# Fused vision-tower layer: first convolution on plain floats, set-up products spread over the second pair of rows, batch-norm scale on ScalarE, router bias on VectorE, and a new order of the work on each engine

## The chip, the cores and the metric

The kernel runs on one core of one Trainium2 chip. The metric is the device time in microseconds (us). Times of before: 876.38, 876.56 and 876.68 us, median 876.56 us.

## The reference, cut to what matters

`x` is (8, 64, 56, 56) float32. Each token sees its 3x3 neighbourhood `t` (576 numbers):

```python
h1 = relu(t @ W1 + b1);  s = sigmoid(h1 @ W2 + b2);  h = (t * s) @ W3 + b3      # token mixer
h = h + linear_recurrence(layernorm(h))      # 128 complex states over the 3136 tokens, output C x + D u
x = layernorm(h)
w = softmax(mean_over_batch(x) @ Wr + br)    # router, 8 experts
z = relu(bn1(x @ W1e + b1e)); z = relu(bn2(z @ W2e + b2e)); h = h + sum_e w_e * (z @ Woe + boe)
```

`bn` scales a column by `g / sqrt(v + eps)` and shifts it.

## The kernel before, in words

The image is worked off in 28 steps of two rows (448 tokens over the batch; channels of the even row in partitions 0 to 63, of the odd row in 64 to 127). Five pairs are in flight: in iteration `it` the kernel does the convolution of pair `c = it`, the gates and the mixing of `a = it-1`, first layer norm and recurrence inputs of `b = it-2`, recurrence output and second norm of `y = it-3`, router and experts of `dd = it-4`, the store of `f = it-5`. `drive` runs iterations 0 to 5 written out (`filling`), 6 to 25 in a loop (20 iterations), 26 to 32 written out (`draining`). Each engine has its own queue, its order written by hand in three lists, for filling, loop and draining; engines meet by semaphores. There is no scheduler.

On PE, accuracy of float32 comes for the convolution, the gates and one mixing product from splitting each operand in a high and a low part (`_hi`, `_lo`, type fp32r) and adding three products; the low parts are made on POOL (`split_x`, `conv_out_low`, `last_gated_low`). The other products are float32. Names that the steps use:

- PE: `gate_pair`, `gate_last` (`w_gate`), `conv_taps` (`w_conv`), `conv_outer` (`w_convC`), `mix_product` (`w_mixA`, `w_mixB`), `own_tokens` (`w_lag`), `states_to_output` (`w_st`), `weights_turn` (transpose of `wtok`), `weights_spread`, `l1_pair`, `l2_pair`, `l3` (`w_l1`, `w_l2`, `w_l3`, shown as `w_l`), `chunk_inputs` (`w_in`), `logits` (`w_rt`, and `br_row` for the bias). Banks 0 to 3 of PSUM rotate through gates, `l1` and `l2`; `conv_taps` and `own_tokens` share bank 5.
- DVE: `gating` (`gated<-gate`), `expert` (`z<-bank,nc2col,wbs`), `chunk_scan` (`z<-decay,u`), `state_rotation` (`n_cos`, `n_sin`), `softmax_max` (`lmax`, `lsub`), up to `weights_low` (`wtok`), `finish` (`fin`).
- POOL: `chunk_sums` (`u`), `output_states` (`xst`), `split_x`. ACT: `tanh` (`gate`), `hidden` (`z<-bank,c1col`), `conv_out` (`h1`).

One-time work: the weights of the recurrence (`g_in`, `w_lag`, `w_in`, `w_st`, `rot`) on DVE and PE, and the batch-norm factors, which are laid on the diagonals of 8 matrices (`adiag`), spread by two products with ones and multiplied into `w_l1` and `w_l2` (`expert_factors`).

## Time and profile before

| | |
|---|---|
| median of 3 runs | 876.56 us |
| profiled execution | 876.82 us, span 874.8 us |
| busy: PE, DVE, ACT, POOL | 830.6, 699.8, 458.7, 350.8 us |
| one iteration of the loop | 28.91 us, 20 of them, from 152.95 to 731.2 us |
| chain that ended last | 86% PE, 8% DVE |

A row of the profile names the line, engine and operation, what it writes `<-` what it reads, the shape, and how many. PE's rows overlap: the distance from one start to the next is what a product costs.

### The profile page before, as it was taken

How to read it: one execution, taken by the hardware profiler on the slowest of the kernel's cores; microseconds unless marked ns; L12 is line 12 of the kernel's file. 1: busy time of each engine (PE TensorE's matmuls, PEld its weight loads, DVE VectorE, ACT ScalarE, POOL GpSimd, SP SyncE). 2: the span in 40 equal slices, each digit the busy share in tenths (PEclk: the TensorE clock that was granted, in tenths of full speed). 3: DMA queues.
4: the chain of work that ended last, by engine and by line, in shares of the span. 5: the costliest groups of instructions: out<-in, count | busy, mean ns of one | idle time of the engine just before them, and what ended most of it. 6: DMA issues, size and time to landing. Idle time of an engine off the chain costs nothing.

```text
span 874.8 us, 20408 instructions
## 1 busy us (share of the span) xinstructions
PE 830.6 (95%) x6593; PEld 489.4 (56%) x6593; DVE 699.8 (80%) x1477; ACT 458.7 (52%) x891; POOL 350.8 (40%) x346
## 2 busy tenths in 40 slices
PE   2778899999999999999999999999999999999986
PEld 1545555665566556655665565555665565655542
DVE  6598887888788878887788778877887787878973
ACT  4344554656465646564555465555555555555433
POOL 4244444334433443344334433443344433433320
PEclk9799999999999999999999999999999999999999
DMA  6312112210221022202220222022201220100000
GB/s 133 79 22 46 30 32 53 54 35 19 52 52 37 15 52 52 44 8 52 52 47 12 46 52 52 11 42 52 52 12 40 52 52 11 45 10 12 12 12 21
DMA packets 131417, 34.21 MB, mean 39 GB/s; under 512 B 124559, under 2 KB 131255, under 8 KB 131383
## 3 DMA queue, kind: packets, MB, share of 16 engines
q1 hardware_dynamic: 129318, 33.18, 17.9%
q10 hardware_dynamic: 2064, 0.60, 0.4%
q8 instruction: 19, 0.31, 0.1%
q14 instruction: 16, 0.12, 0.0%
HBM read 27.33 MB, written 6.42 MB: 39 GB/s over the span
## 4 chain that ended last, share of the span: by engine, by line
PE 86%; DVE 8%; issue 2%; POOL 1%; ACT 1%; ACTq 1%; DMA 0%; DVEq 0%; POOLq 0%
PE bank L1361 78%; PE bank L1473 4%; PE bank L1481 3%; DVE gated L1109 2%; PE bank L1500 1%; PE bank L1532 1%; ACT gate L698 1%; DVE z L1025 0%; DVE w_st L997 0%; POOL rstd L539 0%; DVE z L1206 0%; ACTq L620 0%; DMA w_convC<-in_L_tok_W_dram 0%; DVE hsum L1068 0%; DVE ssum L1077 0%
## 5 line engine op out<-in xcount | busy, mean ns | idle before, releaser
L698 ACT ACTIVATE gate<-bank,b2col 128x448 f32<-128x448 f32 x252 | 146.1, 636 | 149.3 <-PE bank L1361 137.7
L752 ACT ACTIVATE z<-bank,c1col 128x448 f32<-128x448 f32 x224 | 129.2, 638 | 131.5 <-PE bank L1361 131.5
L1361 PE MATMUL bank<-z,w_l 64*64 64x448 f32 (+1 forms) x1344 | 192.2, 552 | 2.2 <-DVE z L1188 1.6
L1188 DVE SCALAR_TENSOR_TENSOR z<-bank,nc2col,wbs 128x448 f32<-128x448 f32 x224 | 140.7, 677 | 43.4 <-PE bank L1361 43.3
L1361 PEld LDWEIGHTS bank<-z,w_l 64*64 64x64 f32 (+1 forms) x1344 | 56.6, 133 | 88.2 <-issue 71.9
L1361 PE MATMUL bank<-xn,w_l 64*64 64x448 f32 x896 | 102.5, 545 | 0.9 <-ACT z L752 0.6
L1109 DVE SCALAR_TENSOR_TENSOR gated<-gate,xa 128x448 f32<-128x448 f32 x162 | 98.5, 631 | 2.8 <-ACT gate L698 2.4
L533 POOL TENSOR_TENSOR rstd<-varr,halfpow 112x8 f32<-112x8 f32 x28 | 47.4, 1694 | 119.2 <-DVE varr L1084 119.2
L1361 PE MATMUL bank<-gated,w_mixA 128*64 128x448 f32 x448 | 95.2, 545 | 0.0
L546 POOL TENSOR_TENSOR h2c<-h,csts 128x448 f32<-128x448 f32 x28 | 32.0, 1142 | 142.4 <-ACT csts L723 142.4
L1361 PE MATMUL bank<-h_hi,w_gate_hi 64*128 64x448 f32 (+1 forms) x252 | 58.6, 418 | 4.8 <-ACT gate L698 4.5
L567 POOL TENSOR_TENSOR xst<-n_cos,n_sin 128x224 f32<-128x224 f32 x28 | 25.6, 913 | 88.2 <-DVE n_sin L1214 88.2
L1361 PEld LDWEIGHTS bank<-gated,w_mixA 128*64 128x64 f32 x448 | 30.2, 137 | 54.8 <-issue 53.0
L1068 DVE TENSOR_REDUCE hsum<-bank 112x8 f32<-112x512 f32 x56 | 38.3, 683 | 26.0 <-PE bank L1473 26.0
L1361 PEld LDWEIGHTS bank<-xn,w_l 64*64 64x64 f32 x896 | 31.2, 132 | 42.0 <-issue 36.6
L539 POOL TENSOR_TENSOR rstd<-varr,halfpow 112x8 f32<-112x8 f32 x28 | 46.1, 1648 | 21.0 <-DVE varr L1084 18.8
L1361 PE MATMUL bank<-h_hi,w_gate_lo 64*128 64x448 f32 (+1 forms) x252 | 52.5, 369 | 0.0
L1361 PE MATMUL bank<-h_lo,w_gate_hi 64*128 64x448 f32 (+1 forms) x252 | 52.3, 365 | 0.0
L560 POOL TENSOR_TENSOR u<-m_cos,m_sin 128x224 f32<-128x224 f32 x28 | 18.6, 664 | 83.8 <-DVE m_sin L1199 83.8
L1361 PEld LDWEIGHTS bank<-xn,w_in 128*128 128x128 f32 x224 | 40.1, 189 | 20.5 <-issue 18.3
L1361 PE MATMUL bank<-xn,w_in 128*128 128x224 f32 x224 | 49.9, 366 | 1.8 <-ACT xn L667 1.8
L1361 PE MATMUL bank<-xst,w_st 128*64 128x112 f32 x896 | 48.3, 258 | 0.0
(225 smaller groups left out, 1613.6 us busy)
## 6 DMA issues: line engine op xcount, KB each, us to landing
out_dram<-ostage SPq DMA_DIRECT2D x56, 112.0 KB
xa<-in_x_dram SPq DMA_DIRECT2D x54, 112.0 KB, 2.9
xc<-in_x_dram SPq DMA_DIRECT2D x52, 112.0 KB, 2.8
xc<-in_x_dram SPq DMA_DIRECT2D x52, 110.0 KB, 2.8
xb<-in_x_dram SPq DMA_DIRECT2D x52, 110.0 KB, 2.8
z<-in_x_dram SPq DMA_DIRECT2D x4, 112.0 KB, 3.1
z<-in_x_dram SPq DMA_DIRECT2D x4, 110.0 KB, 3.2
w2raw<-in_L_tok_W_dram ACTq DMA_DIRECT2D x2, 144.0 KB, 3.1
```

Of the source, the lines that this page charges most:

```text
L533: nc.gpsimd.tensor_tensor(rstd[:, 0, :], varr[:, 0, :], halfpow[:], ALU.pow).then_inc(rstd_ready[0], 1)
L539: nc.gpsimd.tensor_tensor(rstd[:, 1, :], varr[:, 1, :], halfpow[:], ALU.pow).then_inc(rstd_ready[1], 1)
L546: nc.gpsimd.tensor_tensor(h2c[:].rearrange("p (b w) -> p b w", b=NB), h2[:, q, :].rearrange("p (b w) -> p b w", b=NB), middle(csts[:], 1, NB),
L567: nc.gpsimd.tensor_tensor(xst[:, 0:NB], n_cos[:, 0:NB], n_sin[:, NB:], ALU.subtract).then_inc(st_ready, 1)
L698: nc.scalar.activation(gate[:, k % 4, :], g, ACT.Tanh, bias=b2col[:, k:k + 1], scale=0.5)\
L752: nc.scalar.activation(z1[:, k, :], g, ACT.Relu, bias=c1col[:, k // 2:k // 2 + 1])\
L1068: V.tensor_reduce(hsum[:, ln, :], ht, AX_X, ALU.add).then_inc(hsum_ready[ln], 1)
L1109: V.scalar_tensor_tensor(gated[:, k, :].rearrange("p (b w) -> p b w", b=NB), gate[:, k % 4, :].rearrange("p (b w) -> p b w", b=NB), 1.0, g ...
L1188: V.scalar_tensor_tensor(z2[:, k, :].rearrange("p (b x) -> p b x", b=NB), g.rearrange("p (b x) -> p b x", b=NB), nc2col[:, k % 2, k // 2:k ...
L1361: return nc.tensor.matmul(dst, lhsT, rhs, start=start, stop=stop, skip_group_check=True)
L1473: ins = nc.tensor.transpose(bank[B_T][0:BJ, 128 * t:128 * t + 128], src(t), ident)
L1481: ins = nc.tensor.transpose(bank[B_M][:, BJ * t:BJ * t + BJ], xnt[:, ln, 128 * t:128 * t + 128], ident[0:BJ, 0:BJ])
```

## The change

1. **Pair 0's convolution** multiplies the float32 weights and rows directly (4 products in place of 12), so pair 0 is no longer split on DVE, ACT and POOL. Twelve products of ones (128x64) into an unused part of bank 0 are issued ahead of everything on PE.
2. **Recurrence weights**: the block `recurrence_weights` ahead of iteration 1 falls into `lag_products` (at the head of iteration 1) and two `input_turns`, later in iteration 1, in other banks; DVE's copies and tables go to iterations 1 and 2.
3. **Batch norm 1**: its scale is no longer multiplied into `w_l1`, but given to `hidden` as a per-partition scale. Four diagonals, one 512-column product and one multiplication by 512 columns fall away.
4. **Router bias**: the bias product in `logits` goes; DVE adds `br_all` to the logits (`lgb`), one small instruction more in each `softmax_max`.
5. **Order**: all three lists of all four compute engines are rewritten.

```diff
+            pe.wait_ge(pads_zeroed, FILLS)
+            for _ in range(12):
+                nc.tensor.matmul(bank[0][:, TOK:512], onesq[:], onesq[:, 0:512 - TOK], start=True, stop=True,
...
-                        mm(bank[B_M][0:WW, 0:16], fsum[:], w_rt[:], True, False)
-                        mm(bank[B_M][0:WW, 0:16], ones_row[:, 0:WW], br_row[:].rearrange("p r e -> p (r e)"), False, True)\
-                            .then_inc(rt_done, 1)
+                        mm(bank[B_M][0:WW, 0:16], fsum[:], w_rt[:]).then_inc(rt_done, 1)
...
-                        nc.scalar.activation(z1[:, k, :], g, ACT.Relu, bias=c1col[:, k // 2:k // 2 + 1])\
+                        nc.scalar.activation(z1[:, k, :], g, ACT.Relu, bias=c1col[:, k // 2:k // 2 + 1],
+                                             scale=acol[:, 0, k // 2:k // 2 + 1])\
                             .then_inc(z1_ready, 1)
...
-                        V.tensor_reduce(lmax[:], lg, AX_X, ALU.max).then_inc(lmax_ready, 1)
+                        V.tensor_tensor(lgb[:], lg, br_all[:], ALU.add).then_inc(lgb_ready, 1)
+                        after(dve, lgb_ready, dd)
+                        V.tensor_reduce(lmax[:], lgb[:], AX_X, ALU.max).then_inc(lmax_ready, 1)
...
-                for k in range(2 * NQ):
-                    V.tensor_scalar(adiag[:, k, :], ident, acol[:, k // NQ, k % NQ:k % NQ + 1], None, ALU.mult)
+                for k in range(NQ):
+                    V.tensor_scalar(adiag[:, k, :], ident, acol[:, 1, k:k + 1], None, ALU.mult)
...
+                        if isinstance(it, int) and it == 0:
+                            pe.wait_ge(pads_zeroed, FILLS)
+                            pe.wait_ge(conv_in, 16 * loads["conv"])
+                            rows, outer, _ = x_tiles(0, 0)
+                            mm(bank[B_FY][:, 0:TOK], w_conv[:, 3, :], outer, True, False)
+                            for k in range(3):
+                                mm(bank[B_FY][:, 0:TOK], w_conv[:, k, :], rows[:, :, k:k + WW], False, False)
+                            return
...
+            def input_turns(cc):
+
+                if cc == 1:
+                    pe.wait_ge(lag_copied, 1)
```

On PE in the loop, from the last gate product (`gate_last`) on, before:

```order
L1361 MATMUL bank0<-h1_lo,w_gate_hi 128x448
L1361 MATMUL bank5<-xc,w_convC 64x448 x2
...
L1361 MATMUL bank4<-gated,w_mixA 64x448 x2
L1361 MATMUL bank5<-xn1,w_lag 64x112 x12
L1361 MATMUL bank5<-xst,w_st 64x112 x16
L1532 MATMUL bank7<-consts,wtok 32x128
...
L1361 MATMUL bank1<-xn2,w_l1 64x448 x2
```

and the same place in the changed kernel:

```order
L1385 MATMUL bank1<-h1_lo,w_gate_hi 128x448
L1568 MATMUL bank7<-consts,wtok 32x128
...
L1385 MATMUL bank2<-xn2,w_l1 64x448 x2
...
L1385 MATMUL bank5<-xc,w_convC 64x448 x2
...
L1385 MATMUL bank4<-gated,w_mixA 64x448 x3
...
L1385 MATMUL bank5<-xn1,w_lag 64x112 x12
L1385 MATMUL bank5<-xst,w_st 64x112 x16
...
L1385 MATMUL bank7<-wmask,ehalf_r 128x448
```

The transpose of the router weights (`wtok`) moved ahead of the convolution's outer taps, the mixing and the recurrence output; six of the mixing products now stand ahead of `w_lag`, and no longer any between `l1` and `l2`.

On DVE in the loop, from the scan to the router weights that this transpose waits for, before:

```order
L1206 SCALAR_TENSOR_TENSOR z<-decay,u 128x464
L1222 TENSOR_REDUCE fsum<-bank 128x56
L1231 TENSOR_TENSOR fin<-bank,h2c 128x448
...
L1214 TENSOR_TENSOR n_sin<-z,rot 128x448
...
L1109 SCALAR_TENSOR_TENSOR gated<-gate,xa 128x448
L1118 TENSOR_REDUCE lmax<-bank 56x2
L1120 TENSOR_TENSOR lsub<-bank,lmax 56x16
...
L1109 SCALAR_TENSOR_TENSOR gated<-gate,xb 128x448
L1149 TENSOR_TENSOR wtok<-wfull,wtok 56x16
```

and in the changed kernel:

```order
L1234 TENSOR_REDUCE fsum<-bank 128x56
...
L1218 SCALAR_TENSOR_TENSOR z<-decay,u 128x464
L1243 TENSOR_TENSOR fin<-bank,h2c 128x448
...
L1226 TENSOR_TENSOR n_sin<-z,rot 128x448
L1112 TENSOR_TENSOR lgb<-bank,br_all 56x16
L1114 TENSOR_REDUCE lmax<-lgb 56x2
L1116 TENSOR_TENSOR lsub<-lgb,lmax 56x16
...
L1103 SCALAR_TENSOR_TENSOR gated<-gate,xa 128x448
...
L1145 TENSOR_TENSOR wtok<-wfull,wtok 56x16
...
L1103 SCALAR_TENSOR_TENSOR gated<-gate,xc 128x448
```

The softmax now begins ahead of the first gating, with its input in SBUF, and `wtok` is finished behind six gatings instead of nine.

## Rows read from the trace of the kernel before

**Rows 1.** The page: busy time of the engines, and the chain that ended last.

```profile
PE 830.6 (95%) x6593; PEld 489.4 (56%) x6593; DVE 699.8 (80%) x1477; ACT 458.7 (52%) x891; POOL 350.8 (40%) x346
PE 86%; DVE 8%; issue 2%; POOL 1%; ACT 1%; ACTq 1%; DMA 0%; DVEq 0%; POOLq 0%
```

**Rows 2.** Stretches: length, busy PE, PEld, DVE, ACT, POOL; clock, DMA, GB/s.

```profile
200.00:400.00 200.00, 200.00 (x1620) 118.83 (x1616) 163.40 (x326) 109.67 (x213) 83.27 (x77) 1.00 0.18 38
```

**Rows 3.** The same for PE alone, at 70 us.

```profile
70.00:72.00 2.00, 2.00 (x5) 0.60 0.04 8
```

**Rows 4.** PE's timeline, one iteration of the loop: start, length, what.

```profile
413.14 0.47 PE L1361 MATMUL bank<-h_hi,w_gate_hi 64*128 64x448 f32 x2
413.45 0.38 PE L1361 MATMUL bank<-h_hi,w_gate_lo 64*128 64x448 f32 x2
413.65 0.37 PE L1361 MATMUL bank<-h_lo,w_gate_hi 64*128 64x448 f32 x2
...
414.57 0.28 PE L1361 MATMUL bank<-w_rt,fsum 128*56 128x16 f32 x2
414.77 0.27 PE L1361 MATMUL bank<-br_row,ones_row 1*56 1x16 f32 x2
414.98 0.70 PE L1473 MATMUL bank<-consts,h 128*112 128x128 f32 x4
...
420.77 0.97 PE L1361 MATMUL bank<-xc,w_convC 128*64 128x448 f32 x4
...
437.23 4.89 PE L1361 MATMUL bank<-z,w_l 64*64 64x448 f32 x32
442.05 0.47 PE L1361 MATMUL bank<-h_hi,w_gate_hi 64*128 64x448 f32 x2
```

**Rows 5.** DVE's timeline, loop; the last row is a scan of iteration 28.

```profile
411.80 1.42 DVE L1206 TENSOR_TENSOR_SCAN z<-decay,u 128x464 f32<-128x464 f32 x1
...
414.72 0.61 DVE L1214 TENSOR_TENSOR n_sin<-z,rot 128x448 f32<-128x448 f32 x1
415.25 0.61 DVE L1109 SCALAR_TENSOR_TENSOR gated<-gate,xa 128x448 f32<-128x448 f32 x1
415.79 0.16 DVE L1118 TENSOR_REDUCE lmax<-bank 56x2 f32<-56x16 f32 x1
415.98 0.17 DVE L1120 TENSOR_TENSOR lsub<-bank,lmax 56x16 f32<-56x16 f32 x1
...
814.29 1.11 DVE L1206 TENSOR_TENSOR_SCAN z<-decay,u 128x464 f32<-128x464 f32 x1
```

**Rows 6.** POOL's timeline over the same stretch of the loop.

```profile
411.10 1.14 POOL L524 TENSOR_TENSOR xb_lo<-xb,xb_hi 128x448 fp32r<-128x448 f32 x1
415.41 0.98 POOL L567 TENSOR_TENSOR xst<-n_cos,n_sin 128x224 f32<-128x224 f32 x1 [3.17 <-DVE n_sin L1214]
416.35 0.67 POOL L568 TENSOR_TENSOR xst<-n_cos,n_sin 128x224 f32<-128x224 f32 x1
```

**Rows 7.** ACT's timeline, loop: a plain copy, and two of `hidden`.

```profile
429.70 0.56 ACT L721 COPY wbs<-bank 128x448 f32<-128x448 f32 x1
...
430.76 1.19 ACT L752 ACTIVATE z<-bank,c1col 128x448 f32<-128x448 f32 x2
```

**Rows 8.** PE's timeline, start-up: lag products, iteration 2, factors, iteration 4.

```profile
27.59 1.08 PE L1361 MATMUL bank<-ct,g_in 128*128 128x64 f32 x4 [6.79 <-DVE ct L983]
...
46.62 0.47 PE L1361 MATMUL bank<-h_hi,w_gate_hi 64*128 64x448 f32 x2
...
70.11 3.55 PE L1361 MATMUL bank<-z,onesq 128*128 128x512 f32 x4
...
93.72 0.47 PE L1361 MATMUL bank<-h_hi,w_gate_hi 64*128 64x448 f32 x2
```

**Rows 9.** DVE's timeline, start-up: the eight diagonals (in `z`'s room).

```profile
63.33 3.43 DVE L1025 TENSOR_SCALAR z<-consts,acol 128x128 f32<-128x128 f32 x8
```

**Rows 10.** PE's timeline, iteration 29, the output of the recurrence.

```profile
818.22 1.37 PE L1361 MATMUL bank<-xn,w_lag 128*64 128x112 f32 x24 [0.45 <-ACT ostage L714]
```

More of the change, by code:

```diff
@@ L188, in build @@
         br_row = sb("br_row", [1, 2, NE])
+        br_all = sb("br_all", [WW, 2, NE])
+        lgb = sb("lgb", [WW, 2, NE])
         ones_row = sb("ones_row", [1, 128])
@@ L586, in body @@
                     second_power()
+                    split_x(it + 1, (q + 1) % 2)
+                    chunk_sums()
                     mix_weights_once()
[L588 to L589 removed]
                     output_states()
                 elif draining(it):
+                    first_power()
                     conv_out_low()
[L593 removed]
+                    mix_weights_once()
                     last_gated_low()
@@ L1433, in body, with lag_products_once, input_turns_once @@
                 r = (q + 1) % 2
+                def lag_products_once():
+                    if isinstance(it, int) and it == 1:
+                        lag_products()
+                def input_turns_once(cc):
+                    if isinstance(it, int) and it == 1:
+                        input_turns(cc)
                 def gate_pair(k):
@@ L1696, in body @@
                     mix_product(5)
-                    own_tokens()
                     mix_product(6)
                     mix_product(7)
-                    states_to_output()
-                    weights_turn()
-                    l1_pair(2)
-                    weights_spread()
-                    second_turn()
                     l2_pair(0)
                     l1_pair(4)
+                    first_turn_back()
                     mix_product(8)
-                    first_turn_back()
                     l2_pair(2)
@@ L1732, in body @@
                     gate_last()
+                    mix_product(0)
+                    input_turns_once(0)
+                    mix_product(1)
+                    conv_outer()
+                    l1_pair(0)
+                    l1_pair(2)
+                    own_tokens()
+                    mix_product(2)
+                    mix_product(3)
+                    mix_product(4)
+                    mix_product(5)
+                    states_to_output()
+                    mix_product(6)
+                    mix_product(7)
+                    weights_turn()
+                    second_turn()
+                    mix_product(8)
+                    weights_spread()
+                    l2_pair(0)
+                    l1_pair(4)
+                    first_turn_back()
+                    l2_pair(2)
+                    l1_pair(6)
+                    chunk_inputs()
+                    l2_pair(4)
+                    l2_pair(6)
+                    second_turn_back()
+                    l3(0)
+                    l3(1)
+                    l3(2)
+                    l3(3)
+                    l3(4)
+                    input_turns_once(1)
+                    l3(5)
+                    l3(6)
+                    l3(7)
+                else:
+                    gate_pair(0)
+                    gate_pair(2)
+                    logits()
+                    output_turn()
+                    first_turn()
+                    gate_pair(4)
+                    gate_pair(6)
+                    conv_taps()
+                    gate_last()
+                    weights_turn()
+                    l1_pair(0)
+                    lag_products_once()
+                    l1_pair(2)
                     conv_outer()
```

407 lines of the change are left out of this document (194 added, 213 removed).

## The prediction, made before the changed kernel ran

> **What bounds the kernel now.** I read the page first, then the stretches, then the timelines of one iteration. The page gives PE 830.6 of 874.8 us and a chain that runs through PE for 86% of the span [rows 1]. The stretch 200 to 400 shows why: PE is busy for all 200.00 us, DVE for 163.40, ACT for 109.67, POOL for 83.27, at granted clock 1.00 [rows 2]. So in the loop the time is PE's own work, and only two things count: what PE has to do, and whether the new order makes it wait. One iteration is 442.05 - 413.14 = 28.91 us [rows 4]. Counting back nine of them from 413.14, iteration 6 starts at 152.9, and twenty end at 731.1. In front of the loop stand 153 us in which the one-time work is done; behind it some 143 us, of which iterations 26 to 28 are full of PE work and the last four wait on DVE and ACT.
>
> **The loop, what PE saves.** The bias product takes 414.98 - 414.77 = 0.21 us, call it 0.20 [rows 4]. It is removed from each iteration. The order gives a little more. A product of a run comes 0.20 us after the one before (413.45 to 413.65), but 0.31 when it is the first after another tile shape (413.14 to 413.45): each change of shape costs about 0.10 [rows 4]. Counted through the lists, there are 20 such changes in an iteration now and 18 after; one of the two is the bias product itself, so the order saves 0.10. It is the group of mixing products between `l1` and `l2` that is gone. PE's work falls by 0.30, to 28.61 us. The Trainium skill (TensorEngine Tiling (Array Packing), Key Properties) says that a change of tiling mode drains TensorE; the trace agrees, at the 0.10 us just read.
>
> **The loop, what PE may wait for.** I laid the new lists over the durations of the rows. Most waits keep 0.2 to 0.8 us in hand (by my walk: `own_tokens` for `conv_out`, `l1_pair(6)` for `hidden(5)`, the second pair of `l1` for the last tanh, `l2_pair(2)` for the second expert). Two keep nearly nothing.
>
> The first is `weights_turn`, which moves from behind the recurrence output to right behind `gate_last`. Measured from the start of `l2_pair(4)`: PE gets there after 442.05 - 437.23 = 4.82, plus 420.77 - 413.14 = 7.63, less the 0.20 of the bias, 12.25 us [rows 4]. The DVE chain to the same point: first of the four experts at 1.1 (an estimate from the same pair of engines in my walk), four experts 2.38 (to the scan), `fsum` 0.51, the scan, three instructions of 0.53 (414.72 to 415.25) [rows 5], then `lgb`, `lmax`, `lsub` at 0.19 each (415.79 to 415.98) [rows 5], six gatings of 0.535 and five small ones of 0.19. Without the scan and without any wait on POOL this is 1.1 + 2.38 + 0.51 + 1.59 + 0.57 + 3.21 + 0.95 = 10.3, and with a scan between 0.95 and 1.45 it is 11.3 to 11.8: in time by 0.5 us or more.
>
> But DVE and POOL stand in each other's way. The scan of 411.80 takes 1.42 and ends at 413.22, 0.98 after POOL's `xb_lo` ends (411.10 + 1.14 = 412.24); the scan of iteration 28 takes 1.11 [rows 5, 6]. And `xst` takes 0.98 when DVE's gating of 415.25 is still running at its start, 0.67 when not [rows 5, 6]. Today `lsub` reads PSUM and passes beside the second `xst`. After, it reads `lgb` from SBUF and comes just when `xst` starts: it waits for the first `xst` (0.5), and the first gating behind it for the second (0.65 more, less what it would have used). That adds 0.85 to 0.95. In return the scan is freed: `split_x` now stands ahead of `chunk_sums` on POOL, so nothing of POOL runs beside it. The sum is 10.3 + 1.0 + 0.9 + 0.07 for the semaphore = 12.3, against 12.25. I take a wait of 0.1; the ends are 0 (no lock on so small an instruction) and 0.57 (the scan still blocked: 1.45 in place of 1.0). The Trainium skill (SBUF — State Buffer, Who interferes with whom) has the rule: a DVE instruction with two SBUF inputs contends with a GpSimd instruction that reads SBUF, and one with at most one such input does not. By it `lsub` changes sides with this edit; the trace agrees on the scan and on `xst`, and the rule is the ground of the third rival below.
>
> The second is `l2_pair(4)`, which waits for `expert(3)`, now behind `normalise(1)` and its power on POOL. By my walk both come at 23.8 to 23.9 us of the iteration. Ends 0 and 0.3; I take 0 on top, since it lies in the same hole.
>
> **ScalarE's scale** costs ACT something. A copy of 448 columns takes 0.56, `hidden` with its column of biases (1.19 + 0.07 overlap) / 2, about 0.63 [rows 7]: a column operand costs 0.07, and a second one I take at the same, 0.6 us in an iteration in which ACT is idle for 45% [rows 2]. Ends: 0, and twice that. It leaves `conv_out` ready just as `own_tokens` comes. The Trainium skill (ScalarE: Activation LUTs, What ACT_TABLE_LOAD costs) puts each such pointer at about 93 ns, which would be 0.74 us; with either the cover holds.
>
> So an iteration takes 28.61 + 0.10 = 28.7, a gain of 0.2: **-4.0 us** over twenty.
>
> **Start-up.** The early convolution buys next to nothing: PE sits idle for 6.79 us before the lag products, which wait for DVE [rows 8], and in the changed kernel still stand ahead of the first gates. DVE loses two blocked instructions early, but meets POOL's low parts later, which now run without a pause; I expect the lag products at 27 to 28, as today at 27.59. The twelve products of ones end as the constants arrive, some 14 us ahead of the lag products, and heat nothing that lasts; if they ran on, the transposes behind them would be late, with DVE's copies behind those, but nothing of that lies on the path before 27 us. In iteration 1 the convolution is moved ahead of gates 4 to 8, which delays their gatings by about 0.9, and `input_turns(1)` waits for a copy that DVE does behind the eighth gating; I expect iteration 2 at 48.0 in place of 46.62 [rows 8]. Then DVE is what counts up to the factors. It saves half of 3.43 = 1.7 on the diagonals [rows 9] and pays 1.4 lateness and some 1 us of locks by POOL: factors ready at about +0.7. PE then saves one of two products, half of 3.5, or 1.7 at the low clock (mean 0.60 in this stretch) [rows 3, 8]. Iteration 3 starts about 0.9 earlier, and with a shorter `expert_factors` (0.6) and less waiting for tanh iteration 4 starts at 92.0 in place of 93.72 [rows 8]: **-1.7**. Ends: -6 (no locks), +1. Iterations 4 and 5 take (152.95 - 93.72) / 2 = 29.6 each, 0.7 over the loop; the convolution ahead of gate 4 covers half of it, and the bias goes: **-1.1**.
>
> **Draining.** Iterations 26 to 28 save 0.2 each: **-0.6**. In 29 to 31 the second `l1` pair, which today covers DVE's answer to the weight transpose, is done earlier, in front of `own_tokens`, which waits for ACT anyway [rows 10]; then `weights_spread` waits openly for `wmask`, which DVE makes behind `h2` and a normalise. By my walk 0.3 to 0.5 in each of two: **+1.0**, with ends 0 and +2.
>
> **Sum.** Against the profiled 876.82: -4.0 - 1.7 - 1.1 - 0.6 + 1.0 = -6.4, 870.4. The median lies 0.26 lower, so 870.2, and I say 870.
>
> **Rivals.** With w for the wait in each iteration of the loop, the time is 868.2 + 20 w.
> (1) Nothing waits and start-up gives more: w = 0, start-up at -4 to -6: 862 to 866. For it: PE's work is certain, and DVE has 18% to spare. Against it: locks show in every stretch with POOL.
> (2) The order eats its own gain: w about 0.3 to 0.4, at `weights_turn` or at `l2_pair(4)`: 874 to 876. For it: both are within 0.1 of late.
> (3) Slower: the lock of `lsub` and the first gating by `xst`, with a scan that stays blocked, makes `wtok` late by 0.57 at `weights_turn`: 879.6. It decides from w = 0.5 on. For it: both locks stand in the trace [rows 5, 6]. Against it: `split_x` is now ahead of the scan.
> (4) Start-up goes wrong by the later `input_turns`: +3 there, 873.
>
> **How the numbers follow.** Forecast with its neighbours (866 to 873, case 4 in it) 0.50, (1) 0.20, (2) 0.15, (3) 0.15. About 0.2%, 1.75 us, is what a measurement of this kernel can tell from no change. Faster: 0.50 + 0.20 + half of (2), 0.78; slower: most of (3), 0.13; same: 0.09. The range takes in (1) nearly whole and most of (2): 862 to 876.5. The forecast's own is 866 to 873.
>
> **What would show it.** An iteration of the loop at 28.6 to 28.8; `weights_turn` starting within 0.15 us of the end of `gate_last`; `lsub` or the first gating longer than 0.5 and 0.61 beside `xst`; a scan of 1.0; `hidden` at 0.70 to 0.73; iteration 4 at 92. An iteration above 28.9, with PE's queue waiting for `wtok` or for `z`, would make the prediction wrong; so would a start-up that is shorter by more than 4 us.

## The result and the profile after

The changed kernel takes **874.17 us** (median of 7 runs, 872.40 to 874.96) against 876.56 (876.38 to 876.68): ratio 0.9968, 95% interval 0.9958 to 0.9978. It is faster by 2.4 us, where 6.4 had been forecast. The profiled execution took 874.96 us, with a span of 873.0 against 874.8.

First, where the 1.8 us between the two spans come from. PE's product of `w_rt` (the router product) is the mark of an iteration; in the loop it stands 1.42 to 1.43 us after the first gate of an iteration in both kernels.

| mark | before | after | difference | forecast |
|---|---|---|---|---|
| router product of iteration 6 (start-up) | 153.83 | 159.51 | **+5.7** | -2.8 |
| from there to iteration 26 (the loop) | 578.79 | 569.72 | **-9.1** | -4.0 |
| from there to the end (draining) | 142.18 | 143.77 | **+1.6** | +0.4 |

Behind the one small difference stand a loop worth twice what was forecast and a start-up of the wrong sign. The page, to be read against [rows 1]:

```profile
PE 827.6 (95%) x6557; PEld 484.4 (55%) x6557; DVE 680.1 (78%) x1500; ACT 468.1 (54%) x890; POOL 408.1 (47%) x344
PE 85%; DVE 6%; issue 3%; POOL 2%; ACTq 1%; DMA 1%; ACT 1%; SPq 1%; DVEq 0%; POOLq 0%
```

DVE did 19.7 us less and POOL 57 us more, with two instructions fewer. The stretch of [rows 2], after:

```profile
200.00:400.00 200.00, 200.00 (x1641) 117.66 (x1638) 159.15 (x336) 114.45 (x217) 102.69 (x78) 1.00 0.19 40
```

PE is still never idle in this stretch of the loop. Its timeline for the iteration that answers to [rows 4] (start, length, line, what):

```profile
414.49 0.47 PE L1385 MATMUL bank<-h_hi,w_gate_hi 64*128 64x448 f32 x2
...
415.91 0.28 PE L1385 MATMUL bank<-w_rt,fsum 128*56 128x16 f32 x2
416.12 0.70 PE L1536 MATMUL bank<-consts,fin 128*112 128x128 f32 x4
...
421.59 0.37 PE L1385 MATMUL bank<-h_lo,w_gate_hi 128*128 128x448 f32 x1
421.80 0.27 PE L1568 MATMUL bank<-consts,wtok 128*32 128x128 f32 x1
422.00 1.76 PE L1385 MATMUL bank<-xn,w_l 64*64 64x448 f32 x16
...
427.89 1.70 PE L1385 MATMUL bank<-xst,w_st 128*64 128x112 f32 x32
429.43 0.92 PE L1385 MATMUL bank<-gated,w_mixA 128*64 128x448 f32 x4
```

The turn of `wtok` starts 0.21 after the last gate product: no wait. The period is 28.48 (iterations 7 to 26, divided by 19), against 28.91. DVE and POOL in the same place, for [rows 5] and [rows 6]:

```profile
413.67 1.11 DVE L1218 TENSOR_TENSOR_SCAN z<-decay,u 128x464 f32<-128x464 f32 x1
...
416.68 0.47 DVE L1116 TENSOR_TENSOR lsub<-lgb,lmax 56x16 f32<-56x16 f32 x1
417.07 3.28 DVE L1103 SCALAR_TENSOR_TENSOR gated<-gate,xa 128x448 f32<-128x448 f32 x6
...
421.15 0.17 DVE L1145 TENSOR_TENSOR wtok<-wfull,wtok 56x16 f32<-56x16 f32 x1
```

```profile
416.45 0.67 POOL L571 TENSOR_TENSOR xst<-n_cos,n_sin 128x224 f32<-128x224 f32 x1 [3.52 <-DVE n_sin L1226]
417.08 3.81 POOL L572 TENSOR_TENSOR xst<-n_cos,n_sin 128x224 f32<-128x224 f32 x1
```

`lsub` takes 0.47 where it took 0.17, so it waits some 0.3 us beside the first `xst` (forecast: 0.5); but the six gatings behind it run at full speed (3.28 together, 0.54 from one start to the next) and it is POOL's second `xst` that stands still, 3.81 us in place of 0.67 [rows 6]. `wtok` is ready at 421.32, 0.48 before PE asks for it.

Start-up, for [rows 8] on PE and [rows 9] on DVE, and the row of the kernel before for the first of the factors' products:

```profile
69.35 0.61 PE L1361 MATMUL bank<-w_l,c2m 128*32 128x64 f32 x8 [2.47 <-DVE ehalf_r L1043]
```

In the changed kernel:

```profile
28.66 1.12 PE L1385 MATMUL bank<-ct,g_in 128*128 128x64 f32 x4 [9.98 <-DVE g_in L983]
...
48.81 0.52 PE L1385 MATMUL bank<-h_hi,w_gate_hi 64*128 64x448 f32 x2
...
74.88 1.03 PE L1385 MATMUL bank<-w_l,c2m 128*32 128x64 f32 x8 [7.11 <-DVE ehalf_r L1045]
...
76.49 2.08 PE L1385 MATMUL bank<-z,onesq 128*128 128x512 f32 x2
...
97.44 0.47 PE L1385 MATMUL bank<-h_hi,w_gate_hi 64*128 64x448 f32 x2
```

```profile
22.56 1.19 DVE L925 SCALAR_TENSOR_TENSOR stepper<-stepper,powers 128x1 f32<-128x1 f32 x1
23.79 1.06 DVE L919 TENSOR_SCALAR powers<-lam 128x6 f32<-128x6 f32 x1
...
41.85 1.16 DVE L1103 SCALAR_TENSOR_TENSOR gated<-gate,xa 128x448 f32<-128x448 f32 x2 [3.51 <-ACT gate L700]
...
49.16 0.20 DVE L1018 COPY pcol<-bank 128x40 f32<-128x40 f32 x1 [3.46 <-PE bank L1423]
...
60.67 0.69 DVE L1087 TENSOR_TENSOR xnt<-hcent,rstd 112x512 f32<-112x512 f32 x1 [1.54 <-POOL rstd L537]
```

```profile
22.59 1.16 POOL L526 TENSOR_TENSOR xa_lo<-xa,xa_hi 128x464 fp32r<-128x464 f32 x1
23.70 1.12 POOL L528 TENSOR_TENSOR xb_lo<-xb,xb_hi 128x448 fp32r<-128x448 f32 x1
```

Two tiny DVE instructions that take 0.2 elsewhere take 1.1 to 1.2 beside POOL's split; DVE then idles 3.51 for the fifth gate, 3.46 for the transposed norm columns and 1.54 for POOL (before: 2.15 for the ninth gate, and nothing for the other two). PE waits 7.11 for the factors, where it had waited 2.47, and begins them at 74.88 in place of 69.35, 5.5 later. Behind that point the two kernels need about the same time to iteration 6 (84.6 and 84.5 us).

### The profile page after: what moved, and what is told of

The parts are those of the page before. It is cut to its first block, busy times and chain, and to the rows that moved or that the text cites. A ratio compares the mean times of both kernels' runs of the same rounds, so it can differ in the third digit from the quotient of the medians.

```text
span 873.0 us, 20346 instructions
## 1 busy us (share of the span) xinstructions
PE 827.6 (95%) x6557; PEld 484.4 (55%) x6557; DVE 680.1 (78%) x1500; ACT 468.1 (54%) x890; POOL 408.1 (47%) x344
## 4 chain that ended last, share of the span: by engine, by line
PE 85%; DVE 6%; issue 3%; POOL 2%; ACTq 1%; DMA 1%; ACT 1%; SPq 1%; DVEq 0%; POOLq 0%
PE bank L1385 77%; PE bank L1511 3%; PE bank L1519 3%; PE bank L1536 2%; POOL rstd L537 1%; DVE gated L1103 1%; DMA xb<-in_x_dram 1%; DVE rot L968 0%; PE bank L1568 0%; DVE lam L922 0%; DVE stepper L925 0%; ACTq L623 0%; DMA w_convC<-in_L_tok_W_dram 0%; DVE powers L919 0%; DVE hcent L1064 0%
## 5 line engine op out<-in xcount | busy, mean ns | idle before, releaser
L700 ACT ACTIVATE gate<-bank,b2col 128x448 f32<-128x448 f32 x252 | 143.5, 634 | 182.7 <-PE bank L1385 182.2
L754 ACT ACTIVATE z<-bank,c1col,acol 128x448 f32<-128x448 f32 x224 | 154.5, 723 | 31.0 <-PE bank L1385 31.0
L537 POOL TENSOR_TENSOR rstd<-varr,halfpow 112x8 f32<-112x8 f32 x28 | 51.7, 1847 | 162.8 <-DVE varr L1078 162.8
L1103 DVE SCALAR_TENSOR_TENSOR gated<-gate,xa 128x448 f32<-128x448 f32 x162 | 89.9, 609 | 11.0 <-ACT gate L700 11.0
L572 POOL TENSOR_TENSOR xst<-n_cos,n_sin 128x224 f32<-128x224 f32 x28 | 89.5, 3195 | 0.0
L1071 DVE TENSOR_REDUCE ssum<-sq 112x8 f32<-112x512 f32 x56 | 38.1, 680 | 41.7 <-ACT sq L663 41.7
L557 POOL TENSOR_TENSOR gated_lo<-gated,gated_hi 128x448 fp32r<-128x448 f32 x28 | 31.8, 1136 | 80.8 <-ACT gated_hi L732 80.8
L571 POOL TENSOR_TENSOR xst<-n_cos,n_sin 128x224 f32<-128x224 f32 x28 | 18.7, 668 | 99.6 <-DVE n_sin L1226 99.6
L732 ACT CAST gated_hi<-gated 128x448 fp32r<-128x448 f32 x28 | 15.9, 569 | 79.3 <-DVE gated L1103 79.3
L1161 DVE TENSOR_TENSOR h<-bank,h 128x448 f32<-128x448 f32 x28 | 17.4, 623 | 50.8 <-PE bank L1385 50.7
L1385 PEld LDWEIGHTS bank<-xn,w_l 64*64 64x64 f32 x896 | 28.8, 132 | 50.7 <-issue 50.2
L543 POOL TENSOR_TENSOR rstd<-varr,halfpow 112x8 f32<-112x8 f32 x28 | 46.2, 1649 | 14.2 <-DVE varr L1078 14.1
```

The costliest lines, as they stand in the source:

```text
L537: nc.gpsimd.tensor_tensor(rstd[:, 0, :], varr[:, 0, :], halfpow[:], ALU.pow).then_inc(rstd_ready[0], 1)
L543: nc.gpsimd.tensor_tensor(rstd[:, 1, :], varr[:, 1, :], halfpow[:], ALU.pow).then_inc(rstd_ready[1], 1)
L557: nc.gpsimd.tensor_tensor(gated8_lo[:], gated[:, 8, :], gated8_hi[:].bitcast(F32), ALU.subtract)\
L572: nc.gpsimd.tensor_tensor(xst[:, NB:], n_cos[:, NB:], n_sin[:, 0:NB], ALU.add).then_inc(st_ready, 1)
L700: nc.scalar.activation(gate[:, k % 4, :], g, ACT.Tanh, bias=b2col[:, k:k + 1], scale=0.5)\
L754: nc.scalar.activation(z1[:, k, :], g, ACT.Relu, bias=c1col[:, k // 2:k // 2 + 1], scale=acol[:, 0, k // 2:k // 2 + 1])\
```

## The experiments

Seventeen more kernels were run. The results first; the columns are read from each one's profile, except median and interval (ratio to the kernel before, run on the same chip). "It. 6" is the router product of iteration 6, "29" the distance from iteration 29's to 30's, "drain" from iteration 26's to the end.

| run | it. 6 | period | drain | 29 | median | interval |
|---|---|---|---|---|---|---|
| before | 153.83 | 28.91 | 142.18 | 19.56 | 876.56 | |
| after | 159.51 | 28.48 | 143.77 | 21.78 | 874.17 | 0.9958-0.9978 |
| e1 new loop, bias, scale | 152.65 | 28.52 | 143.52 | 20.05 | 868.65 | 0.9895-0.9928 |
| e2 new loop order alone | 153.46 | 28.68 | 142.24 | 19.55 | 872.24 | 0.9941-0.9974 |
| e3 after, tables early | 157.96 | 28.47 | 142.42 | 20.51 | 871.64 | 0.9928-0.9966 |
| e4 after, old draining | 159.72 | 28.47 | 143.57 | 20.05 | 874.05 | 0.9963-0.9984 |
| e5 bias alone | 153.32 | 28.79 | 142.79 | 20.04 | 874.82 | 0.9971-0.9990 |
| e6 scale alone | 152.31 | 29.08 | 143.06 | 19.55 | 879.83 | 1.0024-1.0053 |
| e7 e1 + plain first pair | 151.04 | 28.48 | 143.63 | 20.05 | 866.82 | 0.9878-0.9911 |
| e8 e7 + new draining | 150.84 | 28.48 | 142.50 | 20.51 | 866.43 | 0.9872-0.9905 |
| e9 e8 + new filling order | 156.55 | 28.48 | 142.47 | 20.51 | 871.05 | 0.9927-0.9962 |
| e10 e8 + POOL's list only | 157.38 | 28.48 | 142.52 | 20.52 | 871.26 | 0.9917-0.9951 |
| e11 e8 + convolution ahead | 162.00 | 28.48 | 143.73 | 21.79 | 878.12 | 1.0006-1.0025 |
| e12 after, no idle products | 159.95 | 28.48 | 142.55 | 20.52 | 872.79 | 0.9937-0.9970 |
| e13 after, POOL once | 158.58 | 28.46 | 142.51 | 20.52 | 871.49 | 0.9920-0.9954 |
| e14 after, conv. once | 157.47 | 28.47 | 142.56 | 20.52 | 871.54 | 0.9927-0.9960 |
| e15 lag products behind gates | 157.22 | 28.47 | 143.85 | 21.79 | 872.98 | 0.9928-0.9967 |
| e16 the same, ahead of conv. | 152.49 | 28.47 | 142.44 | 20.51 | 868.66 | 0.9897-0.9931 |
| e17 input turns behind gates | 151.50 | 28.47 | 142.55 | 20.51 | 866.32 | 0.9869-0.9902 |

The new draining order shows iteration 29 at either 20.51 or 21.79. The stretches of the changed kernel and of e13 (busy PE, PEld, DVE, ACT, POOL, then the granted clock) tell why: in the former the clock is 0.92, part of it at the lower level, in the latter 1.00. So 1.3 us of the difference between two such profiles go with the clock. Whether an edit ahead of it sets this off was not tried.

```profile
811.00:833.00 22.00, 20.25 (x174) 10.95 (x171) 18.16 (x40) 8.62 (x16) 6.99 (x7) 0.92 0.04 12
```

```profile
810.00:831.00 21.00, 19.04 (x174) 10.45 (x171) 18.14 (x41) 8.61 (x16) 6.99 (x7) 1.00 0.04 12
```

**e1: the loop's new order, bias and scale, with the rest as before.**

```diff
 pe, loop:   gate_last()
-            conv_outer() ... states_to_output()
             weights_turn()
             l1_pair(0)
             l1_pair(2)
+            conv_outer() ... (and so on as in the change, on four engines)
```

> The kernel before with the changed kernel's order in the loop alone, its router bias on VectorE and its scale on ScalarE; start-up and draining keep their old order and the first pair its split convolution. Theory A (the loop's gain of 0.46 us an iteration is its own, and what start-up and draining lose comes from their new orders): iteration 4 begins at 92 to 94 us, a loop iteration takes 28.4 to 28.5, and the time is 866 to 868. Rival B (start-up loses by the moved bias and scale themselves, by later factors and later tanh): iteration 4 at 96 to 97 us and the time 870 to 872. Rival C (the loop's period depends on what enters it): period above 28.6 and the time above 870.

868.65 us, with a period of 28.52 and iteration 4's router product at 93.76: the loop's gain is its own, and start-up of the changed kernel loses by its order, its moved set-up work or the first pair. But draining stayed at 143.52 in its old order, which my theory did not expect.

**e2: the loop's order alone; e5: the bias alone; e6: the scale alone**, each in the kernel before. e2 is e1 without the lines of e5 and e6, whose cores are

```diff
e5
-                        mm(bank[B_M][0:WW, 0:16], ones_row[:, 0:WW], br_row[:]...)
+                        V.tensor_tensor(lgb[:], lg, br_all[:], ALU.add).then_inc(lgb_ready, 1)
e6
-                for k in range(2 * NQ):
+                for k in range(NQ):
...
+                                             scale=acol[:, 0, k // 2:k // 2 + 1])\
```

> The kernel before with nothing changed but the order of the loop on the four engines. My forecast's accounting (the order saves one change of tile shape, 0.10 us): period 28.8, time 874 to 875. Theory A2 (the order saves 0.25 and the bias product 0.20): period 28.65, time 871 to 872. Rival (the bias product was worth more than its 0.20, since it stood between two tile shapes and in front of DVE's chain; the order alone gives nothing): period 28.9, time 876 to 877.

> The kernel before with the router bias added on VectorE and nothing else changed. By the row of the product (0.20 us) the loop's period is 28.71 and the time 872 to 872.5. Rival (the saving seen between the order alone, 28.69, and order with bias and scale, 28.51, is the scale's or the combination's): period 28.9, time 876 to 877. Draining: if the 1.3 us that draining lost with bias and scale in the old order come from the bias (three more instructions' turn in VectorE's chain of the softmax), iterations 29 and 30 take 20.0 us here; if they come from the scale, 19.5.

> The kernel before with the first layer's scale applied on ScalarE (and w_l1 left unscaled) and nothing else changed. Loop: ScalarE is no bound, period 28.91. Start-up: PE is spared one product of the factors and VectorE four diagonals and a multiplication, iteration 4 at 93.7 to 94.2 in place of 95.1 (its router product). Draining: with hidden 0.085 us longer, eight in an iteration, iterations 29 and 30 at 20.0 and the tail 0.6 longer if this is what draining lost; 19.5 if it is not. Time 876 to 877 in the first case, 875 to 875.5 in the second.

The order alone is worth 0.23 an iteration, near theory A2. With bias and scale on top the changed kernel has 28.48: 0.20 more, the product's own price. In the old order neither came out as expected. The bias alone gives 0.12, since in every second iteration PE waits for `wtok`:

```profile
453.54 0.28 PE L1537 MATMUL bank<-consts,wtok 128*32 128x128 f32 x1 [0.15 <-DVE wtok L1155]
```

The scale alone makes the kernel 3.3 us slower. PE's timeline of e6, with the first pair of `l2` behind the router's spread:

```profile
457.82 0.32 PE L1361 MATMUL bank<-wts,w_cst 32*128 32x56 f32 x2
458.07 0.98 PE L1361 MATMUL bank<-z,w_l 64*64 64x448 f32 x8
459.04 0.98 PE L1361 MATMUL bank<-xn,w_l 64*64 64x448 f32 x8
459.95 1.72 PE L1361 MATMUL bank<-gated,w_mixA 128*64 128x448 f32 x8
```

These eight and eight take 0.97 and 0.91; in the changed kernel such groups take 0.80 and 0.86. The place is where `l2` reads what `hidden` has just written, and `hidden` is what got longer; the profile names no wait there, so that this is the cause is argued and not shown. The new order has the outer convolution, twelve and four mixing products and the recurrence output between `l1` and `l2`, and there the scale costs nothing. (What is gone is the group of eight mixing products behind the first `l2` products, the last row above; the remark ahead of the prediction that no mixing products stand between `l1` and `l2` any longer holds for that place alone.) So scale and bias pay only with the order: a part that loses alone belongs to a set that gains.

**e4: old draining order; e7: first pair plain in the old start-up; e8: e7 with the new draining.** In e4 and e8 the lines under `elif draining(it):` are those of the other kernel on each engine. e7 is

```diff
-            nc.scalar.copy(xb_hi[:], xb[:, 0]).then_inc(xb_split, 1)
-            V.tensor_copy(xa_hi[:], xa[:, 0]).then_inc(x_split, 1)
-            split_x(0, 0)
+                        if isinstance(it, int) and it == 0:
+                            mm(bank[B_FY][:, 0:TOK], w_conv[:, 3, :], outer, True, False)
...
```

> The changed kernel with the old order of draining on all four engines (iterations 26 to 31). Theory A (the new draining order costs, since the expert weights are spread behind the normalise and the second pair of first-layer products no longer covers the weight transpose): iteration 29 falls from 21.8 to about 20 us, and the time is 872 to 872.8. Rival (draining loses by the entry from the loop's new order, or by the second pointer of hidden): no difference, 873.7 to 874.7. A further rival: the new order was a gain in iterations 26, 28 and 30, so the old one costs 0.5 to 1 us, 875.

> The kernel of the first experiment (old start-up and draining, new loop, bias and scale moved) with the first pair's convolution on plain floats added, so the title change alone without its new start-up order. Theory A (VectorE's chain up to the recurrence weights is what start-up waits for; the early convolution frees it of one copy and moves POOL's work forward): the lag products at 26.5 to 27.5, iteration 4 within 0.5 us of the first experiment's 93.8, time 868 to 869. Rival (the earlier convolution lets iteration 0's work run ahead and start-up gains): 866.5 to 867.5. Rival on the other side (the four passes of plain floats, and POOL's low parts of the second pair next to VectorE's recurrence, cost more than they give): 869.5 to 871.

> The kernel of the run above with the changed kernel's draining order added on all four engines. Theory A2 (the new draining order itself gains: iteration 28 at 24.4, 30 at 18.7 against 24.6 and 20.0; what draining lost comes from bias or scale): 1.0 to 1.4 us under the run above, 867 to 867.8. Rival (the gain is eaten by a stretch at half clock in iteration 29, as in the changed kernel's profile, 21.8 us): no difference.

In draining I had the wrong culprit. With bias and scale the old order takes 143.5 to 143.6 (e1, e4, e7), the new one 142.5 (e8): the new order gains 1.1. The loss comes from the moved parts: bias alone +0.6, scale alone +0.9. The medians of e7 and e8 differ by 0.4 only, less than theory A2 had; e8's profiled execution is its fastest, 865.49, and its others reach 867.32. In e5 PE's own work is shorter, but the chain over DVE and ACT to the output store is not, and PE waits 0.93 for it where [rows 10] had 0.45:

```profile
815.65 1.37 PE L1367 MATMUL bank<-xn,w_lag 128*64 128x112 f32 x24 [0.93 <-ACT ostage L717]
```

The plain first pair, in the old start-up, is worth 1.6 us at iteration 6 (e1 to e7), and the lag products start at 26.0 in place of 27.3. By medians it is 1.8: the rival's range.

**e3: tables in iteration 1; e12: no idle products.**

```diff
-                    if isinstance(it, int) and it == 2:
+                    if isinstance(it, int) and it == 1:
                         rotation_table()
```

(e3 does the same with `output_weights`, both behind `input_weights_once`. e12 drops the `for _ in range(12)` loop of products.)

> The changed kernel with one move: DVE makes the rotation table and the output weights in iteration 1, behind the input weights, instead of in iteration 2. Theory A (start-up loses because this one-time work stands behind DVE's wait for the transposed norm columns and behind the next iteration's gating): the wait of 3.5 us on DVE ahead of the columns shrinks under 1 us, PE's wait for the factors falls from 7.1 to 3 to 4 us, iteration 6 begins 3 to 4 us earlier, and the time is 870 to 871.5. Rival (the loss comes from the later input turns, from POOL blocking DVE, and from the convolution ahead of gates 4 to 8): iteration 6 under 1.5 us earlier, time 872.5 to 874.

> The changed kernel without its twelve products of ones. Theory A (they end as the constants arrive, and 10 us of an idle PE follow them before the lag products): no difference, 873.5 to 874.7. Rival (they heat PE for the transposes and the early convolution, whose result feeds ScalarE and iteration 1): 0.5 to 1.5 us slower without them. Rival on the other side (they hold back the transposes behind them, since they end 0.5 us before the constants): up to 0.5 us faster.

Iteration 6 is 1.55 earlier in e3, about the rival's figure. Theory A was right about the waits (that of 3.46 for the columns was gone, PE's for the factors fell to 2.03), but PE waited 5.59 for the ninth gate of iteration 2 instead. The median is 2.5 lower; of the difference between the profiled executions 1.3 is iteration 29. The idle products do nothing that start-up shows (159.95 against 159.51); e12's lower median has no counterpart there, and all that its profile gains on the changed kernel's is iteration 29.

**e9 to e11: the filling order in e8, whole, on POOL alone, and the convolution alone.** e9 and e10 take the lines of `if filling(it):` from the change, on four engines or one; e11 is (with `conv_out()` moved ahead of `tanh(4)` on ScalarE)

```diff
+                    conv_taps()
+                    conv_outer()
                     gate_pair(4)
                     gate_pair(6)
-                    conv_taps()
                     gate_last()
-                    conv_outer()
```

> The kernel of the run above (old start-up order, new loop and draining, first pair on plain floats: 866.4) with the changed kernel's filling order on all four engines, but the one-time work left in its old places: lag products and input turns together ahead of the first gates, ct copies behind the recurrence, tables and input weights in iteration 1. No idle products. If the order of the filling iterations is what costs start-up its 8 us: iteration 4's router product near 99 (against 92.0) and the time 872.5 to 874.5. Rival (the moved one-time work costs it: tables, the copies of ct, the lag weights behind the eighth gating): iteration 4 at 93 to 94, time 867.5 to 869.

> The kernel of the new draining order (866.4) with one engine's filling order changed: POOL splits the next pair's floats ahead of the chunk sums and, in iteration 0, ahead of the mix weights. Theory A (these instructions lock VectorE out of its doublings, as 1.2 us each in the changed kernel's profile, and its chain is what start-up waits for): lag products 1.5 to 2 us later than 26.0, time 867.5 to 868.5. Rival (VectorE makes it up, or the freed chunk sums give it back as in the loop): 866 to 867.

> The kernel of the new draining order (866.4) with the convolution moved ahead of gates 4 to 8 in the filling iterations, on PE and on ScalarE (square and conv_out ahead of the fourth tanh); nothing else. Theory A (VectorE is what start-up waits for, and it idles 1.8 us longer before its fifth gating of iteration 1, in each iteration up to 2): 868.5 to 870, the factors 2 to 3 us later. Rival (iterations 4 and 5, which took 28.65 in place of 28.97 with this order, give it back): 866 to 867.

e9 is the main result on start-up, though iteration 4's router product (97.68) and the median lie between its two theories: of the 8.7 us between e8 and the changed kernel at iteration 6 the filling order costs 5.7. It gives 0.7 back in the loop's first iteration (28.56 in place of 29.23). What is left of the 8.7, 3.0, goes with the places of the one-time work, of which only the tables were moved by themselves (1.55). e10 and e11 missed by far. In e10 the lag products start at 29.07, 3.1 later than in e8 (25.95): theory A's lock, and larger than its 1.5 to 2. The rest comes behind it, since one engine's list against the others' old ones makes new waits: POOL's split stands ahead of the chunk sums and waits for ScalarE, which still splits last, and the scan waits for POOL, 3.81 at 74.79 (1.39 in e8) and again an iteration later. POOL's and DVE's rows of that one:

```profile
97.02 1.19 POOL L525 TENSOR_TENSOR xa_lo<-xa,xa_hi 128x464 fp32r<-128x464 f32 x1 [2.57 <-ACT xa_hi L682]
```

```profile
100.59 1.12 DVE L1209 TENSOR_TENSOR_SCAN z<-decay,u 128x464 f32<-128x464 f32 x1 [3.47 <-POOL u L564]
```

**e13 and e14: one move in one iteration of the changed kernel.** e13 puts `mix_weights_once()` ahead of `split_x` on POOL (it acts in iteration 0 alone); e14 is

```diff
+                    if it != 1:
                         conv_taps()
                         conv_outer()
                     ...
                     gate_last()
+                    if it == 1:
+                        conv_taps()
+                        conv_outer()
```

and the same with `conv_out()` on ScalarE.

> The changed kernel with one move on POOL, in effect in iteration 0 alone: the mix weights are made ahead of the second pair's split, not behind it. Theory A (the split locks VectorE out of three instructions of its doublings, 1.1 us each, ahead of the lag products): lag products at 26.5 to 27.5 in place of 28.66, iteration 6 1 to 2 us earlier, time 872 to 873. Rival (the wait moves to the fifth gating or to the norm columns): no change at iteration 6, 873.5 to 874.7.

> The changed kernel with one move on PE and ScalarE in iteration 1 alone: the convolution behind gate_last and conv_out behind the last tanh, as the old order has it; all other iterations keep the new order. Theory A (the convolution takes 4.5 us at the low clock and VectorE idles 3.5 us before its fifth gating): that wait falls to 2 us or less, iteration 6 comes 1.5 to 3 us earlier, time 871 to 872.5. Rival (VectorE meets the norm columns or the second pair's x earlier and waits there): the wait ahead of the columns grows by as much, no change, 873.5 to 874.7.

The lag products on PE and the fifth gating on DVE in e13:

```profile
25.81 1.12 PE L1385 MATMUL bank<-ct,g_in 128*128 128x64 f32 x4 [5.55 <-DVE g_in L983]
```

```profile
40.09 1.16 DVE L1103 SCALAR_TENSOR_TENSOR gated<-gate,xa 128x448 f32<-128x448 f32 x2 [4.59 <-ACT gate L700]
```

In e13 the lag products start at 25.81, 2.85 earlier: the lock by POOL is real. Only 0.93 of it arrives at iteration 6. DVE idles 4.59 before the fifth gating in place of 3.51, and this has to do with TensorE's clock, which my theory left out. PE runs the lag products, the first gates and a part of the convolution at the lower level, with products 0.37 apart in place of 0.21, and the clock rises at 36.0 us in e13 but at 36.4 in the changed kernel: e13's convolution, which starts 2.84 earlier, ends only 1.76 earlier. What sets the moment is not shown. In e4, with the changed kernel's start-up untouched, it is 38.3, and DVE idles 4.29 at the same gating. The stretch 36 to 38 us in the changed kernel and in e4 (length, busy PE, granted clock):

```profile
36.00:38.00 2.00, 2.00 (x12) 0.90 0.57 121
```

```profile
36.00:38.00 2.00, 2.00 (x8) 0.50 0.55 115
```

So a difference of 0.8 us in this wait can come without an edit; at iteration 6 e4 is within 0.2 of the changed kernel (159.72). In e14 the idle time before the fifth gating is gone, 3.11 of it comes back ahead of `w_in`, and 2.0 us arrive. The two medians, 871.49 and 871.54, are 2.6 to 2.7 below the changed kernel's; of the difference between the profiled executions 1.3 is iteration 29.

**e15 to e17: the lag products and input turns elsewhere.** The base is e8, with the copies of `ct` moved ahead of the recurrence and the input turns split in two as in the change. PE's filling list, where the once-lines act in iteration 1 alone:

```diff
e15                        e16                          e17
 gate_pair(6)               gate_pair(6)                +lag_products_once()
 conv_taps()               +if it == 1: gate_last()      gate_pair(0)
 gate_last()               +lag_products_once()          ...
+lag_products_once()       +input_turns_once(0)          gate_pair(6)
 conv_outer()               conv_taps()                 +input_turns_once(0)
 ...                       +if it != 1: gate_last()     +input_turns_once(1)
```

> New loop, new draining, plain first pair, old order of the filling iterations, no idle products, tables in iteration 1, and the lag products of iteration 1 behind its last gate instead of ahead of its first. Theory A (in both kernels the first gates wait 6.8 to 10 us for lag products that nothing needs yet, and VectorE then idles 5.5 + 2.4 + 2.1 us for them and the gates): gates of iteration 1 at 23 to 25 in place of 32.0, VectorE idle 10 to 3 or less up to the factors, iteration 6 4 to 7 us earlier than 150.8, time 860 to 863. Rival (VectorE's work is what counts, it cannot gate before its recurrence ends at 26, and the idle time moves behind): 864 to 867.

> The kernel of the last run with the ninth gate, the lag products and the first input turn of iteration 1 ahead of its convolution. Theory A (start-up of both kernels loses by the lag products in front of the gates): VectorE gates all nine from 27 on without the 11.7 us of idle time, the factors 3 to 6 us ahead of 67.3, time 861 to 864. Rival (VectorE meets the next thing that PE or POOL has not done yet: the convolution still starts at 35, so h1 of pair 1 and with it the gates of iteration 2 are no earlier): 865 to 867.

> The kernel of the run before last's base (old start-up order, new loop and draining, plain first pair: 866.4) with the copies of ct ahead of the recurrence and the sixteen input turns of iteration 1 behind its eighth gate; the lag products stay ahead of the first gate. Theory A (what stands on PE between the recurrence and the first gates delays VectorE's first gating one for one): first gates 1 to 1.4 us earlier than 32.0, factors as much earlier, time 865 to 865.6. Rival (the wait moves to the fifth gating or to the input weights' copy): 866 to 867.

In e15 and e16 the gates of iteration 1 come at 22.8 and 22.3 in place of 32.0, and iteration 6 is 6.4 and 1.7 us later than in e8. First the convolution on PE's timeline in e15, then a row of DVE's in e16:

```profile
35.54 0.71 PE L1385 MATMUL bank<-xb_hi,w_conv_hi 128*128 128x448 f32 x1 [7.96 <-issue]
```

```profile
44.46 0.76 DVE L1011 COPY w_in<-bank 128x256 f32<-128x256 f32 x2 [12.27 <-PE bank L1411]
```

The convolution of pair 1 starts at 35.5 in e15 and 36.2 in e16, when POOL's split has ended (its second part starts at 34.31 and 34.93, in e8 at 30.09). The split is behind the mix weights, one of which takes 4.67 us in e15 and 5.24 in e16 beside DVE's gatings (0.54 without). DVE's idle time from 13 us to the factors, added up, is 10.0 in e8, 12.9 in e16, 17.6 in e15: it was moved, not removed. e17 shows the same on a small scale: 0.8 less before the first gating, 0.45 more before the fifth and 0.45 before the ninth, and a median (866.32) that can't be told from e8's. Theory A of these three fell. What bounds start-up below e8 was not found.

## Why the prediction was wrong

- **What bounds the kernel**: right; PE is busy for 200 of 200 us in both.
- **PE's saving, 0.30**: too small. It is 0.43, 0.20 the bias product (as read) and 0.23 the order, where I had 0.10. The term that was too small is the order's: I had priced it by one change of tile shape, the entry of the mixing products between `l1` and `l2`, and by my count every change cost the same. The rows show that they do not. The bias product stood between other shapes at the price of any product, 0.20 to 0.21 [rows 4]. And the turn of `wtok` costs by its place. Before, the outer convolution starts 0.30 after the last gate product, and the `w_st` products take 1.66 from their start to the turn's:

```profile
420.47 0.37 PE L1361 MATMUL bank<-h_lo,w_gate_hi 128*128 128x448 f32 x1
420.77 0.97 PE L1361 MATMUL bank<-xc,w_convC 128*64 128x448 f32 x4
...
424.27 1.73 PE L1361 MATMUL bank<-xst,w_st 128*64 128x112 f32 x32
425.93 0.28 PE L1532 MATMUL bank<-consts,wtok 128*32 128x128 f32 x1
```

  In the changed kernel's rows above, the turn starts 0.21 after the last gate product, and `w_st`, with mixing products behind it, takes 1.54 (427.89 to 429.43). That is 0.09 and 0.12, nearly all of the 0.23. The mixing products' own change, which I had counted, gives less than 0.1, and other changes about take it back. 20 x 0.13 is 2.6 us of the miss. The first iteration in the loop gives 0.5 more (28.53 in place of 29.42), and that by the filling order ahead of it: with the old one it takes 29.23 (e8).
- **The wait of 0.10 at `weights_turn`**: not there, another 2.0 us. The scan was freed (1.11 in place of 1.42), `lsub` was held (0.47), but the 0.65 put on the first gating fell on POOL. The Trainium skill (SBUF — State Buffer, Who interferes with whom) states that the order of issue, and not the shape of the operation, decides who blocks. The trace agrees: the first gating starts at 417.07, the second `xst` at 417.08. And it shows what I had missed: six DVE instructions back to back (3.28) held POOL through all of them (3.81). The third rival rested on the wrong loser.
- **The scale**: its price was nearly right. `hidden` has a mean of 0.723 against 0.638, 0.085 more, where I had 0.07. The Trainium skill (ScalarE: Activation LUTs, What ACT_TABLE_LOAD costs) has about 93 ns for such a pointer; the trace is near it, at 85. That the cover held was right in the new order alone; in the old one the scale costs 3.3 us (e6).
- **Start-up, -2.8**: the failed step, by two of its terms; 5.7 came. Its 151.0 at iteration 6 is what bias, scale and plain first pair give with the old start-up order (150.84, e8). That the figures meet is chance, since the forecast was for the new order, which with its places for the one-time work adds 8.7.
  - "Factors at +0.7" came at +5.5. "Lag products at 27 to 28" came at 28.66, and where I had the gatings 0.9 late for the convolution, DVE idled 3.51 in place of nothing at the fifth. I had sized each stall from PE's rows. DVE's idle time (the brackets of its timeline from 13 us to the factors, added up) is 16.1 us against 10.1 before. Its busy time over that stretch is 44.2 against 44.7: of the 2.6 saved on the diagonals (0.88 in place of 3.43) most went again in other rows, among them one-column products held beside POOL (2.61 at 18.55, 2.22 at 62.60). One wait, the 3.46 at `pcol`, I had not foreseen at all: `batch_norm_columns` waits for a PE transpose that stands behind the products of iteration 1, and both tables now stand behind it. Not every microsecond idle is one lost: e13 has 17.0 idle, 41.3 busy, and its factors come 1.85 earlier than the changed kernel's.
  - Behind the factors I had a gain of 3.5 us to iteration 6 (one product of two, shorter factors, less waiting). None came: 84.6 us against 84.5. Iteration 4's first gate, forecast at 92.0, came at 97.44. The product that fell away was worth its price: `z,onesq` takes 2.08 in place of 3.55. But PE's clock took some of it back: from 74.8 to 84 us the granted clock is 0.68, where from 69 to 78 it had been 0.81, by an estimate from these two figures 1.2 us of PE's work at full clock (9.2 x 0.32 less 9 x 0.19). Where the rest of the 3.5 went stays open.
- **Rival (4)** had start-up going wrong, and 873: the nearest in kind, with +3 for the later `input_turns` where the whole of start-up came 8.5 over the forecast. How much of this the input turns are was not measured alone.
- **Iterations 4 and 5, -1.1**: measured +1.0 (30.99 + 28.65 against 29.67 + 29.02).
- **Draining, +0.4**: 1.6, of which 1.3 goes with the clock in iteration 29. The 0.3 that is left is near the forecast by luck, for order and parts had opposite signs from mine: the order gains 1.1, the moved parts cost 1.3.
- **The first pair on plain floats, "next to nothing"**: it gains 1.6 to 1.8 us. PE does wait for DVE there, as I said, but DVE itself gets to the lag products 1.3 us earlier (e1 to e7).

The sum of the profiled spans missed by 4.6 us, as what is left of -5.1 in the loop, +8.5 in start-up and +1.2 in draining.

## What to carry to other kernels

Where a kernel has several orders for its phases, judge them one at a time, each by the engine that bounds its phase: here the new loop gained 8.5 us (e8) and the new start-up, with its places for the set-up work, put 8.7 on, and the version with the new loop and draining and the old start-up (e8, 866.43 us, ratio 0.9889, 0.9872 to 0.9905) beats both kernels. A list belongs to the lists of the other engines; moving one alone (e10, e11) measures the mismatch too. Here a stall on the engine that start-up waits for was not made up by what stands behind it; it moved.

## What the runs showed of the hardware

- A POOL instruction with SBUF inputs beside a run of DVE's gatings is held for the whole run: the second `xst` at a mean of 3.195 us against 0.668 for the first, `rstd` 4.62 against 1.65, a mix weight 4.67 and 5.24 (e15, e16) against 0.54. DVE's gatings kept 0.54 from one start to the next.
- Beside POOL's splits and low parts, DVE instructions on one to six columns, 0.2 us alone, take 1.1 to 2.6: there DVE is the one that is held.
- What a change of tile shape costs on PE goes by the pair: the next product starts 0.20 to 0.21 us later, as without a change, from 128\*56 to 1\*56 [rows 4] and from 128\*128 to 128\*32, but 0.30 later from 128\*128 to 128\*64; `w_st` (128\*64) takes 1.66 ahead of a 128\*32 product and 1.54 ahead of a 128\*64 one.
- Programs with the same draining order pass iteration 29 in 20.51 or 21.79 us, with granted clock 1.00 or 0.92 (e13 and the changed kernel); what decides it was not tried.
- Programs with the same start-up get the full clock at 36.4 us (the changed kernel) or 38.3 (e4).
